# Row buffers for all but eight of 40 groups in a two-phase expert stage, with the padding written between the row loads

### What does this kernel compute?

```python
q, k, v = x @ w_q.T + b_q, x @ w_k.T + b_k, x @ w_v.T + b_v
attn = softmax(q @ k.T / sqrt(128))
x = layernorm(x + (attn @ v) @ w_out.T + b_out)
probs = softmax(x @ Wr + br)                      # 16 experts
topk_w, topk_idx = top_k(probs, 2)                # weights divided by their sum
h = gelu(layernorm(x @ W1[e] + b1[e], g1[e], be1[e]))
y = sum over the two experts of topk_w * (h @ W2[e] + b2[e])
x = layernorm(x + y)
```

### What does the change do?

There are 32 row buffers where there were 12, so that only groups 32 to 39 wait for the delivery of another group. SP loads eight groups, writes the padding of the second list and of the partial rows, loads groups 8 to 19 and, once the second list is complete, groups 20 to 39; the loop over phase two then issues partial rows alone. The last tile of the last group of each phase is computed but not scattered, and the counts that wait for deliveries follow it.

```diff
--- before.py
+++ after.py
@@ -62,9 +62,9 @@
 
     PHASE = -(-(N // P + E) // CHUNK)
     GROUPS = 2 * PHASE
-    ROW_BUFFERS, OUT_BUFFERS, PARTIAL_BUFFERS = 12, 3, 4
+    ROW_BUFFERS, OUT_BUFFERS, PARTIAL_BUFFERS = 32, 3, 4
     PLACE, TOKEN, GATE = D, D + 1, D + 2
-    assert CHUNK * PHASE <= P and 2 * E <= P and PHASE > ROW_BUFFERS
+    assert CHUNK * PHASE <= P and 2 * E <= P and GROUPS > ROW_BUFFERS > PHASE
 
     with ExitStack() as ctx, ExitStack() as late:
         def sb(name, shape, dt=F32, stack=None):
@@ -258,6 +258,10 @@
         def rows_buffer(C):
             return {B: 2, A: 3}.get(C, C % 2)
 
+        def delivered_tiles(g):
+
+            return CHUNK - 1 if g % PHASE == PHASE - 1 else CHUNK
+
         def within(g):
             return 0 <= g < GROUPS
 
@@ -272,7 +276,8 @@
             engine.wait_ge(rows_in[g % ROW_BUFFERS], 16 * CHUNK * (g // ROW_BUFFERS + 1))
 
         def await_delivery(engine, g):
-            engine.wait_ge(delivered[g % OUT_BUFFERS], 16 * CHUNK * (g // OUT_BUFFERS + 1))
+            engine.wait_ge(delivered[g % OUT_BUFFERS],
+                           16 * sum(delivered_tiles(i) for i in range(g % OUT_BUFFERS, g + 1, OUT_BUFFERS)))
 
         def expert_registers(engine, name):
             return [engine.alloc_register(f"{name}{i}") for i in range(CHUNK)]
@@ -357,23 +362,22 @@
                 for c in range(2):
                     sp.wait_ge(scattered[s][c], 16 * CHUNK * (CHUNKS // 2))
 
-            LEAD = 7
+
+            FIRST = 8
             await_scattered(0)
-            for g in range(ROW_BUFFERS):
+            for g in range(FIRST):
                 rows(g)
             pads(1, range(0, E, 4))
-            for g in range(ROW_BUFFERS, PHASE):
+            for g in range(FIRST, PHASE):
                 rows(g)
             await_scattered(1)
-            for g in range(PHASE, PHASE + LEAD):
+            for g in range(PHASE, GROUPS):
                 rows(g)
             sp.wait_ge(part_pad_in, 16 * E)
             for g in range(PHASE - OUT_BUFFERS, PHASE):
                 await_delivery(sp, g)
             for g in range(PHASE, GROUPS):
                 partial_rows(g)
-                if within(g + LEAD):
-                    rows(g + LEAD)
             for g in range(GROUPS - OUT_BUFFERS, GROUPS):
                 await_delivery(sp, g)
 
@@ -481,7 +485,7 @@
                 else:
                     pool.wait_ge(result_taken, g + 1)
                 target, size = (out_rows_v, N) if second(g) else (partial, E * REGION)
-                for t in range(CHUNK):
+                for t in range(delivered_tiles(g)):
                     index = rows[:, t, column:column + 1].bitcast(U32)
                     pool.indirect_dma_start(
                         target, bass.IndirectOffsetOnAxis(ap=index, axis=0), row_out[g % OUT_BUFFERS][:, t, :], None,
```

### What did one profiled run look like?

The page is one execution under the profiler, slowest core; times in us unless marked ns, Lnnn a source line. Parts: engine busy times, 40 slices in busy tenths (PEclk is TensorE's granted clock), DMA queues, the critical chain, the costliest instruction groups (busy, mean ns, idle before and its releaser), DMA issues.

```text
span 587.0 us, 12439 instructions
## 1 busy us (share of the span) xinstructions
PE 499.6 (85%) x3019; PEld 388.7 (66%) x3019; DVE 432.7 (74%) x2069; ACT 357.8 (61%) x868; POOL 354.9 (60%) x450
## 2 busy tenths in 40 slices
PE   8999999999999999999984579959998368888740
PEld 5877777777777778777763257747876256666530
DVE  5879788778887788888876357747877188888970
ACT  3757987567665766657652046646776257877740
POOL 1011157576566665766777776775777347767775
PEclk9999999999999999999997699989999769898855
DMA  5900000011001100010000565555431145555310
GB/s 171 276 12 1 1 18 30 29 37 33 20 24 39 38 25 23 29 39 32 29 29 29 138 150 141 152 149 139 110 95 52 41 127 148 139 147 144 107 45 0
DMA packets 54677, 43.85 MB, mean 75 GB/s; under 512 B 10825, under 2 KB 48409, under 8 KB 54608
## 3 DMA queue, kind: packets, MB, share of 16 engines
q1 hardware_dynamic: 44240, 25.44, 16.8%
q0 software_dynamic: 9216, 17.07, 8.9%
q10 hardware_dynamic: 1152, 0.54, 0.4%
HBM read 22.73 MB, written 22.35 MB: 77 GB/s over the span
## 4 chain that ended last, share of the span: by engine, by line
PE 52%; DVE 12%; SPq 11%; issue 10%; POOL 8%; DMA 3%; ACT 3%; POOLq 0%; ACTq 0%; DVEq 0%
PE value_sum L599 9%; PE turned L579 9%; POOL partial_rows L486 5%; SPq L346 5%; PE scores L499 5%; PE scores L501 4%; PE scores L500 4%; SPq L353 4%; PE work L608 2%; PE value_sum L501 2%; PE value_sum L499 2%; PE value_sum L500 2%; SPq L338 2%; DVE raw_max L1053 2%; DVE row_out L1339 2%
## 5 line engine op out<-in xcount | busy, mean ns | idle before, releaser
L446 POOL DMA_INDIRECT routed_rows<-x,place x128 | 125.7, 982 | 46.8 <-issue 33.7
L486 POOL DMA_INDIRECT out_dram<-row_out,row_in x80 | 78.7, 984 | 42.2 <-issue 25.1
L486 POOL DMA_INDIRECT partial_rows<-row_out,row_in x80 | 78.8, 984 | 31.0 <-issue 22.5
L1053 DVE TENSOR_REDUCE raw_max<-scores 128x1 f32<-128x1024 f32 x64 | 78.2, 1221 | 15.5 <-PE scores L501 14.9
L943 ACT ACTIVATE actT<-turned,g_cols 128x128 f32<-128x128 f32 x160 | 60.4, 457 | 41.6 <-PE turned L755 41.6
L825 ACT ACTIVATE probs<-scores,minus_max 128x1024 f32<-128x1024 f32 x64 | 72.1, 1127 | 9.6 <-DVE minus_max L1055 9.6
L579 PE MATMUL turned<-ident,probs 128*128 128x128 f32 x512 | 67.1, 274 | 2.7 <-ACT probs L825 2.5
L836 ACT COPY pT<-turned 128x512 f32<-128x512 f32 x64 | 37.4, 585 | 45.0 <-PE turned L579 45.0
L579 PEld LDWEIGHTS turned<-ident,probs 128*128 128x128 f32 x512 | 58.2, 141 | 10.0 <-ACT probs L825 5.1
L599 PE MATMUL value_sum<-pT,x_tok 128*128 128x512 f32 x128 | 60.2, 594 | 0.0
L499 PE MATMUL scores<-xT_hi,qT_hi 128*128 128x512 f32 x128 | 55.3, 432 | 0.2 <-DVE xT_lo L1005 0.2
(11 more groups left out here) (225 smaller groups left out, 1145.1 us busy)
## 6 DMA issues: line engine op xcount, KB each, us to landing
row_in<-routed_rows SPq DMA_DIRECT2D x160, 66.0 KB
partial_in<-partial_rows SPq DMA_DIRECT2D x80, 64.0 KB
x_tok<-in_L_attn_x_dram SPq DMA_DIRECT2D x8, 512.0 KB, 4.6
routed_rows<-x,place POOLq DMA_INDIRECT x128, 2.4
routed_rows<-pad_row SPq DMA_DIRECT2D x24, 66.0 KB
partial_rows<-row_out,row_in POOLq DMA_INDIRECT x80
out_dram<-row_out,row_in POOLq DMA_INDIRECT x80
partial_rows<-pad_row SPq DMA_DIRECT2D x16, 64.0 KB
```

Of the source, the lines that this page charges most:

```text
L446: pool.indirect_dma_start(routed[s], bass.IndirectOffsetOnAxis(ap=place[rows_buffer(C)][:, t, s:s + 1], axis=0), x1[rows_buffer(C)][:, t, ...
L486: pool.indirect_dma_start(target, bass.IndirectOffsetOnAxis(ap=index, axis=0), row_out[g % OUT_BUFFERS][:, t, :], None, bounds_check=size ...
L1053: then(dve.tensor_reduce(raw_max[:, b:b + 1], scores[b][:], AX.XY, ALU.max, negate=True))
```

### How long did it take before?

| | |
|---|---|
| time, median of 3 | 587.8 us (587.28 to 588.1) |
| profiled execution, its own time | 588.84 us |
| its span | 587.0 us |
| granted TensorE clock, mean | 0.932 |
| busy: PE, DVE, ACT, POOL | 499.6, 432.7, 357.8, 354.9 us |
| scatters on POOL, phase one and two | 80 in 78.8 us busy, 80 in 78.7 us busy |

### What was predicted before the run?

The prediction took POOL's scatters to set the pace of both row phases. Its terms summed as 587.8 + 8.5 - 2.7 - 1.3 - 1.5 = 590.8 us, range 586.0 to 594.0.

### Did it help?

New time over old: 1.006, so slower.

The changed kernel takes 591.23 us (median of 6 runs, 590.28 to 593.69) against 587.95 us (587.28 to 588.92) for the kernel before: the ratio is 1.006, 95% interval 1.0036 to 1.0083, so 3.3 us slower. The prediction was 590.8. The profiled execution has a span of 589.8 us where that of before has 587.0.

What follows compares the result with a forecast made beforehand.

Steps and rivals of the forecast that it cites:

- The padding holds group 8 back and POOL with it, +8.5 us.: Phase one: padding after group 8 delays its turn 13 us; POOL's last scatter start moves from 460.6 to 469.1, +8.5 us.
- Phase two starts 2.7 us sooner, since its second partial group no longer waits behind row loads.: Start of phase two: second partial group is issued one group of row loads sooner on SP, -2.7 us.
- One scatter less in each phase, -1.3 each.: POOL's scatters: one fewer per phase; phase two's is -1.3 us, phase one's is already counted in the +8.5.
- Phase two loses 1.5 us of the waits of POOL.: Phase two: of POOL's 3.3 us of waits for ACT beyond those at the start, 1.5 us are taken back.
- The strongest other outcome: POOL's lead covers half of late group 8 (+4), phase two loses all 3.3 us of waits: about 585.1; faster 0.20.

### Why was the prediction right?

Main cause: the changed kernel is 3.3 us slower (591.23 against 587.95) because the padding of the second list and of the partial rows, about 19 us of issue on SP's queue, moved from behind the twelfth group's row loads to behind the eighth's. PE got group 8 at 379.1 instead of 368.1 us, and POOL, whose scatters set the pace of both phases, stood still for 12.7 us where its longest wait in phase one had been 4.55. Two runs show it from both sides: with the padding alone put back behind group 12, the changed kernel took 585.26 us (0.9933 of before, 7.5 us less), and the kernel before with the padding alone moved took 598.09 us (1.0149, 8.9 us more).

The Trainium skill, "DMA: Bandwidth & Descriptors", section "Anatomy of one DMA — SWDGE (gpsimd) path", says that DMA engines don't wait on semaphores and that a wait happens on the issuing sequencer. This case agrees as far as it goes: in the kernel before, SP stood 12.1 us at the row loads for deliveries (five waits), and all behind them in its order stood too.

Point by point:

- *The padding holds group 8 back and POOL with it, +8.5 us.* The mechanism was right, the size too large: phase one's last scatter came 6.6 us later (467.2 against 460.6). The padding was done by 375.0 instead of 376.5, and the turn of group 8 came at 379.1 instead of 381; from there to the next scatter were 8.4 us. The forecast had taken 8.1 from the turn of group 12 before the change, a turn behind 5.8 us of idle PE, after which the granted clock was 0.50 too (392 to 396 us); so the price of the lower clock was in the sum without being named there.
- *Phase two starts 2.7 us sooner, since its second partial group no longer waits behind row loads.* This is the step that failed. The gap from the last scatter of phase one to the first of phase two went from 14.8 to 14.2 us, 0.6. The price of the row loads was nearly right (2.5 us at that place); that VectorE was busy for most of that time was not looked at: before the change it had waited only 0.61 us for the second group. A load that comes earlier is worth the wait it ends, not the time by which it comes earlier.
- *One scatter less in each phase, -1.3 each.* Putting both back cost 3.3 us in the comparison of ratios and 1.2 and 1.4 us in the length of the phases.
- *Phase two loses 1.5 us of the waits of POOL.* It lost 1.8: 103.0 us against 106.1, of which one scatter is 1.3. VectorE's 8.7 us of waits for partial rows in phase two (11 of them) are gone; nearly all of that was slack, because POOL was the slower.

The sum of the terms was +3.0 and the measured difference +3.3. Two errors of about 2 us, one each way, took each other out: the path was right, but that the total is off by only 0.3 us is luck.

The strongest other outcome, a faster kernel through a lead of finished groups on POOL, did not come. Before the change POOL took up group 4 at 375.2 us, 1.95 us after VectorE had finished it; where POOL stood waiting it took a group up after 0.8 us, so the lead was 1.15 us. The turn of group 8 came 10.9 us late, and PE, its granted clock down to 0.50 after the idle time, needed 2.47 us more from that turn to group 4's result. 10.94 + 2.47 - 1.15 = 12.26 us is what the start of group 4's scatters moved by (375.2 to 387.4).

What the change could have brought was hidden twice. With the padding behind all of phase one's loads POOL never waited longer than 0.5 us behind its first scatter, and yet the kernel took 585.35 us, no better than with it behind group 12: SP's own issue had become the limit (by 1.8 us already with the padding behind group 12), since it was done with 40 groups of rows and the padding at 464.1 us, 4.5 us after phase one's last delivery. Holding eight of those groups back into phase two gave 579.88 us (0.9847 of before). The same holding back with the padding behind group 8 gave 592.85 us, nothing. That the early loads themselves, by crowding the DMA engines, cost the changed kernel its time is ruled out by two of the runs: with all of them and the padding behind group 12 the kernel was faster than before (585.26 us), and without any of them, the padding alone moved, it was slower (598.09 us).

### What carries over to other kernels?

Loads that a consumer needs and writes that it needs much later share one issuing queue in the order of the program: price the block in microseconds of issue (here 32 writes, 19 us) and compare it with the lead of the consumer at exactly that place before putting it between two loads. Add what PE loses behind the gap when its granted clock falls in it (here 2.5 us after 10.9 us of idle time). When a wait is taken away, recompute which of the others ends last: here the queue's total of issue was 4.5 us behind, and 5 of the 12.7 us that POOL's wait had cost needed one more edit. Where a load is to come sooner, read the wait that its consumer has now; that is the most it can give.

### What did the runs show of the hardware?

The first scatters of phase one came at 353.8 to 354.3 us in three of the profiled executions and at 356.7 to 357.7 us in the other five, whose engines run the same instructions up to that point. What differs is the granted TensorE clock from 340 to 352 us: the upper level (2.4 GHz) throughout, or 0.57 to 0.58 of it on average, since it was 0.50, the lower level of 1.2 GHz, from 342 to 350 us. The columns are the stretch, its length, busy us and instructions of the engines, the granted clock, the DMA share and GB/s. The changed kernel:

```profile
340.00:352.00 12.00, 10.26 (x74) 7.84 (x75) 8.30 (x51) 5.33 (x15) 9.01 (x10) 1.00 0.62 153
```

The changed kernel with the padding behind group 12:

```profile
340.00:352.00 12.00, 11.49 (x57) 8.93 (x58) 6.67 (x40) 3.90 (x11) 9.26 (x10) 0.58 0.64 158
```

PE had waited 1.6 to 2.0 us for group 0's rows just before that stretch, in all eight. The Trainium skill, "TensorE: Matmul & The Clock Gate", section "What's actually happening", says that the gate's timing is free-running and isn't reset when the kernel starts, so that the point of the change varies between executions, by some 500 ns. This case agrees that it varies, but by far more: the same code got either level for 8 us or more. No run here shows the reason. The clock is not the whole of it: in the two executions with groups held back, group 0's rows came some 1.1 us later too. The 3 us are as large as the effect of the whole change, so a difference of two single profiles at this place says little. The profiles before and after the change both had the upper level there, and the times compared are medians.

PE's wait for group 8 shows the cost of the clock by itself. Eight matmuls that lead to group 4's result took 1.16 us at a granted clock of 1.00 and 2.08 us at 0.50, and the clock stayed at 0.50 until 386 us, though PE worked almost without a pause from 379 us on.

A copy with a start address from a register took SP 0.33 us and the next followed 0.52 us after it, so that a group of four with its address loads came to 2.7 us (32 groups in 86.73 us). One scatter on POOL took 0.98 us and 0.30 more until the next, where it waited for nothing, in all eight kernels; in the kernel before that held with 138 GB/s on the DMA engines (400 to 420 us) and with 39 (440 to 460 us).
